# A one-core decoder layer with routed experts: the reload of the routed results waits for counted scatters, on one queue, into other rooms

## The edit

Where the reload waited for the scatters of all 62 tiles, it now waits for those of the used tiles alone. VectorE computes, once, behind the turned rows of tile 8, how many used tiles lie in each of the 8 buffers, times 16 (what one landed scatter adds to its semaphore). SP reads the 8 numbers into registers behind its last tile load and waits for each semaphore to reach its number. All 12 loads are now issued by SP; ScalarE waits for no scatter and issues none of them. The results are loaded into the rooms of q_heads and ctxT_v, no longer into those of k_heads2 and v_pairs, since tiles may still be at work in the first of these. The scatters themselves are all still made.

```diff
--- before.py
+++ after.py
@@ -149,6 +149,7 @@
         tile_row_f = sb("tile_row_f", [P, TABLE])
         t_expert = sb("t_expert", [1, TABLE], I32)
         t_row = sb("t_row", [1, TABLE], I32)
+        t_landed = sb("t_landed", [1, NB], I32)
         logit_sum = sb("logit_sum", [P, NG])
         top_experts = sb("top_experts", [P, 4, 8], mybir.dt.uint32)
         mean_var3 = sb("mean_var3", [P, NG, 2])
@@ -185,9 +186,9 @@
 
         ctx_kv_room = k_heads2[:, :, :, :].rearrange("p a o m -> p (a o m)")
         v_pairs_room = v_pairs[:, :, :, :, :].rearrange("p g a b c -> p (g a b c)")
-        routed_y = [ctx_kv_room[:, 0:2048].rearrange("p (g e) -> p g e", e=E),
-                    ctx_kv_room[:, 2048:4096].rearrange("p (g e) -> p g e", e=E),
-                    v_pairs_room[:, 0:2048].rearrange("p (g e) -> p g e", e=E)]
+        routed_y = [q_heads_room[:, 0:2048].rearrange("p (g e) -> p g e", e=E),
+                    q_heads_room[:, 2048:4096].rearrange("p (g e) -> p g e", e=E),
+                    ctxT_v[:, :, :, :].rearrange("p o a b -> p (o a b)").rearrange("p (g e) -> p g e", e=E)]
         x2T = ctxT_k[:, :, :, :].rearrange("p o a b -> p (o a b)")
         gatesT = ctx_kv_room[0:NE + 1, 3072:4096].rearrange("p (a b) -> p a b", a=2)
         h_shared = xT[:, :].rearrange("p (a b c) -> p a b c", a=2, b=2)
@@ -255,6 +256,7 @@
         s_ends = sem("s_ends")
         s_filled = sem("s_filled")
         s_tables = sem("s_tables")
+        s_landed = sem("s_landed")
         s_x_tile = [sem(f"s_x_tile{k}") for k in range(NB)]
         s_tile_turned = sem("s_tile_turned")
         s_x_tileT = sem("s_x_tileT")
@@ -324,13 +326,12 @@
         CHAIN_BANK = (5, 4, 5, 4)
         SHARED_TILES = (10, 16, 22, 25, 28, 31)
 
-        def reload_y(queue, half):
+        def reload_y(queue):
             for c in range(NC):
                 for k in range(TOPK):
-                    if (c + k) % 2 == half:
-                        queue.dma_start(routed_y[k][:, 4 * c:4 * c + 4, :],
-                                        y_tok[NT * P:NT * P + TOPK * T, :].rearrange("(k p g) e -> k p g e", g=NG, p=P)[k][:, 4 * c:4 * c + 4, :]
-                                        ).then_inc(s_y_loaded[c], 16)
+                    queue.dma_start(routed_y[k][:, 4 * c:4 * c + 4, :],
+                                    y_tok[NT * P:NT * P + TOPK * T, :].rearrange("(k p g) e -> k p g e", g=NG, p=P)[k][:, 4 * c:4 * c + 4, :]
+                                    ).then_inc(s_y_loaded[c], 16)
 
         def shared_bank(k, a):
             return bank[4 + a] if k >= 6 else bank[2 * (k % 2) + a]
@@ -410,9 +411,12 @@
                     sp.wait_ge(s_y_tile, t - NB + 1)
                     sp.wait_ge(s_y_rows, (t - NB) // 4 + 1)
                 sp.dma_start(x_tile[:, t % NB, :], x_srt[bass.ds(row_of[t % 4], P), :]).then_inc(s_x_tile[t % NB], 16)
+            sp.wait_ge(s_landed, 1)
+            landed = [sp.value_load(t_landed[0:1, k:k + 1], min_val=16 * (TOPK * T // P // NB), max_val=16 * (TABLE // NB))
+                      for k in range(NB)]
             for k in range(NB):
-                sp.wait_ge(s_y_scattered[k], 16 * ((NT + NB - 1 - k) // NB))
-            reload_y(sp, 0)
+                sp.wait_ge(s_y_scattered[k], landed[k])
+            reload_y(sp)
             for c in range(NC):
                 sp.wait_ge(s_final, c + 1)
                 if c == NC - 1:
@@ -1136,9 +1140,6 @@
                     shared_gelu(6 + SHARED_TILES.index(i))
 
 
-            for k in range(NB):
-                act.wait_ge(s_y_scattered[k], 16 * ((NT + NB - 1 - k) // NB))
-            reload_y(act, 1)
             for c in range(NC):
                 act.wait_ge(s_rstd3, 4 * c + 4)
                 for g in range(4 * c, 4 * c + (4 if c < NC - 1 else 2)):
@@ -1552,6 +1553,14 @@
             expert_of = None
             for t in range(NS):
                 expert_of = expert_staged(t, expert_of)
+
+            def tiles_landed():
+
+                routed(dve.tensor_scalar(tile_expert_f[0:1, :], tile_expert_f[0:1, :], float(NE), 16.0, ALU.is_lt, ALU.mult))
+                with nc.allow_low_precision(reason="whole numbers below 2**24"):
+                    dve.tensor_reduce(t_landed[0:1, :], tile_expert_f[0:1, :].rearrange("p (j k) -> p k j", k=NB), AX_X,
+                                      ALU.add).then_inc(s_landed, 1)
+
             for c in range(NC - 1):
                 shared_result(c)
             for t in range(NT):
@@ -1560,6 +1569,8 @@
                     shared_result(NC - 1)
                 if t % 4 == 1:
                     tile_rows(t - 1)
+                if t == NB:
+                    tiles_landed()
                 if NS <= t + 2 < NT:
                     expert_of = expert_staged(t + 2, expert_of)
```

## The program it belongs to

```python
...
weights = jax.nn.softmax(x @ gW + gb, axis=-1)
topv, topi = jax.lax.top_k(weights, TOP_K)                      # TOP_K = 3, 15 experts
gated = (jax.nn.one_hot(topi, E_ROUTER, dtype=weights.dtype) * topv[..., None]).sum(axis=-2)
router_out = _expert_stack(x, rW1, rb1, rW2, rb2)
router_enc = jnp.einsum('ebtd,bte->btd', router_out, gated)
return shared_enc + router_enc + x                              # a layer norm follows
```

## The kernel as it stood

| what | value |
|---|---|
| median of 3 runs | 331.24 us (330.93 to 332.44) |
| the profiled execution's own time | 331.02 us |
| its span | 329.2 us |
| busy: TensorE, VectorE, ScalarE, GpSimd | 247.3, 213.5, 191.7, 189.5 us |
| the 62 scatters of results, line 1699, busy | 60.2 us |
| DMA traffic | 31.32 MB, mean 95 GB/s |
| granted TensorE clock, mean | 0.887 |

### Its profile

The page is one execution under the profiler, slowest core; times in us unless marked ns, Lnnn a source line. Parts: engine busy times, 40 slices in busy tenths (PEclk is TensorE's granted clock), DMA queues, the critical chain, the costliest instruction groups (busy, mean ns, idle before and its releaser), DMA issues.

```text
span 329.2 us, 7035 instructions
## 1 busy us (share of the span) xinstructions
PE 247.3 (75%) x2319; PEld 184.4 (56%) x2319; DVE 213.5 (65%) x558; ACT 191.7 (58%) x423; POOL 189.5 (58%) x183
## 2 busy tenths in 40 slices
PE   2889898868786867966878988999999999701600
PEld 1766766646453433442655567898899999600100
DVE  4559899988999999999368700254545777200740
ACT  1587997536897776674851512287755888600060
POOL 4433244631354566998877775077666777770670
PEclk9999999998999998999675996599999999955755
DMA  7976001115000001691112411233333344116422
GB/s 217 412 184 119 2 2 34 34 38 158 0 2 0 2 1 36 183 391 47 49 40 88 143 49 49 67 109 94 91 98 96 107 118 119 60 48 216 175 63 65
DMA packets 38196, 31.32 MB, mean 95 GB/s; under 512 B 12960, under 2 KB 31408, under 8 KB 37776
## 3 DMA queue, kind: packets, MB, share of 16 engines
q1 hardware_dynamic: 32448, 21.08, 21.5%
q0 software_dynamic: 3520, 7.27, 6.5%
q10 hardware_dynamic: 2192, 2.52, 2.4%
HBM read 19.38 MB, written 11.47 MB: 94 GB/s over the span
## 4 chain that ended last, share of the span: by engine, by line
PE 36%; DVE 28%; issue 12%; ACT 11%; POOL 6%; DMA 4%; ACTq 0%; DVEq 0%; SPq 0%; POOLq 0%
PE psum L819 7%; PE psum L828 6%; PE psum L697 6%; DVE prob_sums L1319 5%; DVE maxes L1313 5%; PE psum L685 4%; POOL y_tok L1699 3%; PE psum L699 2%; ACT q_heads L877 2%; PE psum L811 2%; DMA v_pairs<-y_tok 2%; ACT k_heads L887 2%; PE psum L447 2%; PE psum L464 2%; DMA bias_cols<-b_col 1%
## 5 line engine op out<-in xcount | busy, mean ns | idle before, releaser
L1699 POOL DMA_INDIRECT y_tok<-k_heads,y_rows x62 | 60.2, 971 | 32.1 <-ACT k_heads L1133 18.7
L1659 POOL DMA_INDIRECT x_srt<-v_blocks,slot x48 | 47.6, 991 | 16.9 <-issue 13.7
L1125 ACT ACTIVATE k_heads<-psum,k_heads 128x128 f32<-128x128 f32 x124 | 38.9, 367 | 28.9 <-PE psum L819 21.9
L1632 POOL TENSOR_TENSOR k_heads<-k_heads,inv_sums 128x1024 f32<-128x1024 f32 x16 | 30.9, 1939 | 20.1 <-DVE inv_sums L1324 19.8
L828 PE MATMUL psum<-k_heads 128*128 128x128 f32 x248 | 38.9, 280 | 2.6 <-ACT k_heads L1125 2.6
L819 PE MATMUL psum<-k_heads 128*128 128x128 f32 x248 | 39.4, 283 | 0.4 <-DVE k_heads L1550 0.4
L1550 DVE COPY k_heads<-psum 128x128 f32<-128x128 f32 x62 | 17.9, 290 | 27.4 <-PE psum L811 26.6
L828 PEld LDWEIGHTS psum<-k_heads 128*128 128x128 f32 x248 | 33.3, 195 | 3.3 <-ACT k_heads L1125 3.3
L819 PEld LDWEIGHTS psum<-k_heads 128*128 128x128 f32 x248 | 34.1, 199 | 1.6 <-DVE k_heads L1550 1.0
L1620 POOL TENSOR_TENSOR probs<-probs,inv_sums 128x512 f32<-128x512 f32 x16 | 16.8, 1048 | 25.0 <-DVE inv_sums L1210 25.0
L1534 DVE COPY k_heads<-expert_w 128x514 f32 x62 | 28.3, 463 | 4.0 <-issue 2.5
(11 more groups left out here) (159 smaller groups left out, 555.2 us busy)
## 6 DMA issues: line engine op xcount, KB each, us to landing
expert_w<-e_w SPq DMA_DIRECT2D x1, 4369.0 KB, 16.1
k_heads<-x_srt SPq DMA_DIRECT2D x62, 65.0 KB, 1.9
x_srt<-pad SPq DMA_DIRECT2D x16, 65.0 KB, 2.5
xT<-x_t SPq DMA_DIRECT2D x4, 256.0 KB, 6.9
x_rows<-x_n SPq DMA_DIRECT2D x1, 1024.0 KB, 9.7
ctxT_k<-ctx_k SPq DMA_DIRECT2D x1, 1024.0 KB, 11.6
ctxT_v<-ctx_v SPq DMA_DIRECT2D x1, 1024.0 KB, 13.5
v_scr<-v_rows SPq DMA_DIRECT2D x4, 256.0 KB, 6.2
```

The source lines that it names most:

```text
L1125: ins = act.activation(h_tile[:, t % 2, a, :], bank[2 + t % 2][:, P * a:P * a + P], ACT.Gelu, bias=stage[:, t % NS, EW - 2 + a:EW - 1 + a])
L1632: pool.tensor_tensor(probs2[:, p % 3, :].rearrange("p (t h) -> p t h", t=B), probs2[:, p % 3, :].rearrange("p (t h) -> p t h", t=B), inv_s ...
L1659: pool.indirect_dma_start(out=x_srt, out_offset=bass.IndirectOffsetOnAxis(ap=slot[:, n:n + 1], axis=0), in_=payloads[:, g, k, :], in_offse ...
L1699: pool.indirect_dma_start(out=y_tok, out_offset=bass.IndirectOffsetOnAxis(ap=y_rows[:, t:t + 1].bitcast(mybir.dt.uint32), axis=0), in_=y_t ...
```

## Forecast, written ahead of the run

The prediction took GpSimd's scatters to bound the kernel where the change acts. Its terms, 8.2 + 0.7 - 0.5 - 0.1, gave a gain of about 8.3 us, hence 322.9 us, with a range of 320.8 to 325.4.

## Timing with the edit

Run time went down by 3.5%.

The changed kernel takes 320.35 us (median of 10 runs, 317.93 to 323.18), beside 331.55 us (median of 10 runs, 330.58 to 332.9) for the kernel before: 11.2 us less. The ratio is 0.9645, with a 95% interval of 0.9612 to 0.9678. The ratio is taken from the means of the fast runs alone (the 323.18 us is of a slow one), so it stands for a little more than the medians do, 11.8 us, with 10.7 to 12.9 as its interval. That is faster, as forecast, but beyond the forecast of 322.9 us and just outside its range of 320.8 to 325.4. The profiled execution took 321.3 us, its span is 319.5 us.

What follows compares the result with a forecast made beforehand.

Steps and rivals of the forecast that it cites:

- GpSimd's scatters set the start of the reload, not TensorE or ScalarE: At the end of the tile loop: GpSimd, one scatter per 1.27 us, is behind; the reload begins only after its last scatter.
- 6 or 7 unused tiles, so a reload 7.6 to 8.9 us earlier: At the reload's wait: 55 or 56 used tiles estimated, 1.27 us saved per unused one; booked as 8.2 us gained.
- 0.5 to 1 us less to the first chunk on one queue: In the reload: chunk 0's loads go first, no longer mixed with chunk 1's; booked as 0.7 us gained.
- 0 to 1 us lost on the last chunks through the single queue and the trailing scatters: At the reload's end: six more issues on SP and scatters sharing the queues may slow it; booked as 0.5 us lost.
- The strongest way to the other side: In the reload: one queue lands the last chunk some 10 us later, eating the head start, about 332 us; no separate chance.
- GpSimd would not hold up the norm: After the reload: scatters go on until 295.9 us, GpSimd is next needed at 297 to 301, so no delay.
- At most 0.3 us for the counting, mostly hidden: On VectorE: two small operations cost at most 0.3 us, mostly behind GpSimd's backlog; booked as 0.1 us lost.

## Review

### Why the prediction was right in its mechanism and low in its size

The forecast was 322.9 us, with a range of 320.8 to 325.4; the changed kernel takes 320.35 us. The main cause of the gain: in the kernel before, the reload of the routed results began only when GpSimd, which issues one scatter per 1.265 us and was the last engine to finish the tiles, had landed all 62. 54 tiles are used, so 8 scatters were awaited for rows that nobody reads, 8 x 1.265 = 10.1 us. With only that wait put back, the kernel took 331.43 us, ratio to before 0.999 (0.9906 to 1.0074), where the changed kernel has 0.9645 (0.9612 to 0.9678), 320.35 us. With a wait for 58 tiles, four of the eight unused ones among them, it took 325.29 us, about half way.

Point by point:

- GpSimd's scatters set the start of the reload, not TensorE or ScalarE: right. Before, TensorE ended its tiles near 287.0 us and ScalarE near 287.5, the last scatter started at 294.94 and the reload at 297.38. The 2.44 us between the last two is the scatter's landing (2.23 us on the chain of waits) and SP's waits. The Trainium skill, page DMA: Bandwidth & Descriptors, section on the anatomy of one DMA on the gpsimd path, gives about 2.0 us of fixed cost plus the bytes over 436 GB/s for one DMA, an estimate of 2.15 us for these 64 KB; the trace agrees with it, with 2.23 us.
- 6 or 7 unused tiles, so a reload 7.6 to 8.9 us earlier: this is the step that failed. It took half a tile of rounding up for each of the 15 experts, 55 or 56 used tiles. The changed kernel's trace counts them: the awaited scatter starts at 286.27 us and the last at 296.39, eight later. So 54 tiles are used and 8 are not. The term was 8.2 us and had to be 10.1; that is 1.9 of the 2.9 us missing. By itself it would have put the forecast at 321.0 us, still within the range. The number depends on the routing alone and could have been counted: the reference, run on its inputs, gives 54. Between the two profiles the reload starts only 8.67 us earlier, which looks like a hit, but in the changed kernel's the last scatter is also 1.45 us later than before.
- 0.5 to 1 us less to the first chunk on one queue: right, by its lower end. The first addition came 5.72 us after the start of the reload before and 6.14 with the early wait on two queues; on one queue it came after 5.19 in the changed kernel, 4.83 with the full wait, 5.36 with the wait for 58 tiles and 5.07 without the scatters of the unused tiles.
- 0 to 1 us lost on the last chunks through the single queue and the trailing scatters: the second part of what was missed. The last load did land later, 13.1 us after the start of the reload instead of 11.5 (12.0 with the full wait on one queue). But it landed after 13.4 us with two queues and after 13.0 without the trailing scatters, so in a reload that starts early neither of the two is the reason by itself, and what is stays open. And the end hardly followed: in the kernel before and in the four other variants the chain of waits runs over the first chunk, not the last ones. The norm ended 22.38 us after the start of the reload against 23.40 before, about 1.0 us gained where 0.2 was booked. Of this, 0.5 us is the first chunk's earlier landing, and 0.4 us are TensorE's first four matmuls, 3.35 us against 3.75 in each of the other five profiles, as the granted clock rose from 0.50 (293.9 to 296.8 us) to 0.99 (296.8 to 299.6 us). That 0.4 us belongs to the execution, not to the queue. Leaving out the trailing scatters changed nothing that can be measured (319.86 us, ratio 0.9638, interval 0.9567 to 0.9708).
- The strongest way to the other side, a single queue that lands the last chunk some 10 us later: it did not happen, the last load landed 1.6 us later. The DMA engines moved 340 to 380 GB/s once the first chunk was there. The Trainium skill, page DMA: Bandwidth & Descriptors, section "Issuing engines are not separate DMA queues", says that transfers run on the same 16 DMA engines whichever engine starts them, and that a second issuing engine only saves sequencer time. The traces agree: issuing took 4.0 us on two queues against 6.3 on one, and the last load landed after 13.4 against 13.1 us.
- GpSimd would not hold up the norm although it still scatters until 297.35 us: right. Its addition of chunk 1 started at 297.37 against a load that let VectorE start at 296.79, 0.6 us late, but it ended 1.86 us behind VectorE's start (297.37 plus 1.28, less 296.79), where it had been 1.81 before (305.41 plus 1.76, less 305.36), and after it GpSimd still waited 0.9 us for VectorE's statistics.
- At most 0.3 us for the counting, mostly hidden: the two operations took 0.43 us of VectorE, more than that, but the pace of 1.0 us per tile was unbroken beside them, so hidden is right.

With 10.1 us for the tiles and about 1.0 us for the rest the sum is 11.1 us, beside 11.2 by the medians and 10.7 to 12.9 by the interval of the ratio. That the two agree so closely is in part luck, since 0.4 of the 1.0 us is the clock in one profile. Over all six profiles the norm ended 22.4 to 23.0 us after the start of the reload on one queue and 23.4 to 23.8 on two, so the queue is worth between 0.4 and 1.4 us; the intervals of the times, 0.7 to 0.8% to either side in these comparisons, are too wide to say more. The rooms were not varied alone.

### What to carry to other kernels

Where a program is written for the largest number of tiles and the data fill fewer, look which wait behind the loop still counts the unused ones: each cost one period of the slowest engine of the loop here (GpSimd, 1.265 us), and a count that the chip takes from its own tables is enough to lift the wait. It did not need the work to be skipped: the trailing scatters cost nothing beside the reload that could be measured. When the size of such a gain is forecast, count the tiles from the data: an average over the experts was 1.5 tiles off here, 1.9 of the 2.9 us that were missing. And ask which of several loads the end waits for: a cost on the last chunks was booked against a chain that ran over the first.

### What the runs showed of the hardware

- The indirect scatters of GpSimd take 0.96 us each, and in every one of these executions some take up to 1.13 to 1.26 us instead; the mean was 971 ns before and 990 ns after. Together with the start of the stage this moves the last scatter by up to 2.8 us between executions (294.8 to 297.6 us), as much as a quarter of the whole gain. The cause was not tried.
- Twelve loads of 256 KB, with scatters beside them, had the last one landed 13.1 us after the first was issued by one queue and 13.4 by two; 13.0 on one queue without those scatters. Where the reload began behind all 62 scatters it was 12.0 us on one queue and 11.5 on two. What makes the early reload slower was not tried.
- The same four matmuls took 3.75 us at a granted clock of 0.50 in five executions and 3.35 us in the one in which the clock rose before their end.
